# Key-value products in a PSUM bank, and one bank in place of two for the gate chunks

### What is the reference?

```python
def step(S, inp):                       # attention, one token after the other
    qt, kt, vt, ft = inp
    S = exp(ft)[..., None, None] * S + kt[..., :, None] * vt[..., None, :]
    o = einsum('bhk,bhkv->bhv', qt, S)
    return (S, o)
...
h = einsum('td,edh->eth', xf, W0) + b0[:, None, :]            # experts
g = silu(einsum('td,edh->eth', xf, W1) + b1[:, None, :])
y = einsum('eth,ehd->etd', h * g, W2) + b2[:, None, :]
out = einsum('te,etd->td', combine, y)
...
xn = layernorm(x)
x = x + attention(xn) + experts(xn)
```

### What was edited?

The key-value product is written into PSUM bank 2 in place of an SBUF tile with two halves, and the scan reads it there. It now has one buffer and not two, so a product waits for the scan of the one before, and it stands behind the scan and the expert work of its step on VectorE, no longer ahead of them. The bank comes from the expert chunks: the gate product has bank 0 alone (before banks 0 and 2 by turns), so TensorE starts it when ScalarE has read the chunk before; the hidden product has banks 1 and 3 by turns, as before.

```diff
-        g_ps, h_ps = ([bank[2 * (c % 2) + i] for c in range(HC)] for i in range(2))
+        g_ps, h_ps = [bank[0]] * HC, [bank[1 + 2 * (c % 2)] for c in range(HC)]
+        kv_ps = bank[2]
...
-        kv = sb("kv", [P, 2, UNIT], to=late)
...
-                wait(dve, state_ready, at - 1)
-                dve.tensor_tensor(kv[:, v % 2], v_wide[:, v], k_cur[:, par], mul).then_inc(kv_ready, 1)
+                wait(dve, state_ready, at)
+                dve.tensor_tensor(kv_ps[:, :], v_wide[:, v], k_cur[:, par], mul).then_inc(kv_ready, 1)
...
-                dve.tensor_tensor_scan(state[:, v % 2], decay[:, par], kv[:, v % 2], 0.0, mul, add
+                dve.tensor_tensor_scan(state[:, v % 2], decay[:, par], kv_ps[:, :], 0.0, mul, add
                                        ).then_inc(state_ready, 1)
...
                     if full:
+                        scan(u, par, v)
+                    if c == 1:
+                        bias_here(u, q)
+                    block_part(2 * u + q, q, c, first and q == 0)
+                    if full:
                         if v + 1 < HD:
                             kv_product(u, par, v + 1)
                         elif more:
                             kv_product(u + 1, 1 - par, 0)
-                        scan(u, par, v)
-                    if c == 1:
-                        bias_here(u, q)
-                    block_part(2 * u + q, q, c, first and q == 0)
...
-                for i, out_ps, freed, signal in ((1, g_ps[c], gated_ready, g_done), (0, h_ps[c], hidden_ready, h_done)):
+                for i, out_ps, freed, count, signal in ((1, g_ps[c], gated_ready, n, g_done),
+                                                        (0, h_ps[c], hidden_ready, n - 1, h_done)):
                     first = HID * i + P * c
-                    wait(pe, freed, n - 1)
+                    wait(pe, freed, count)
```

### Where does the old version spend its time?

How to read it: one execution, slowest core, us unless ns; L and a number is a source line. 1 busy time by engine, 2 the same in 40 slices (tenths; PEclk the granted TensorE clock), 3 DMA queues, 4 the chain that set the end, 5 groups by cost and what they waited for, 6 DMA issues and landing times. The chain is left out here.

```text
span 829.7 us, 13090 instructions
## 1 busy us (share of the span) xinstructions
PE 615.3 (74%) x3363; PEld 457.1 (55%) x3364; DVE 596.6 (72%) x1089; ACT 360.2 (43%) x812; POOL 498.0 (60%) x352
## 2 busy tenths in 40 slices
PE   4345666553799879989888778797988878878950
PEld 3223422222577757767566656576866656656840
DVE  7555489681889978898798885878888879773310
ACT  3232447661325444643445434355354543542520
POOL 2323500003268777677777868778777786787884
PEclk9995669895799979999999998889999999999895
DMA  4267529615798877797787886859788687665543
GB/s 125 91 227 253 186 95 289 218 38 153 228 263 214 210 217 183 189 283 168 190 220 180 240 209 142 234 123 274 162 212 232 158 240 192 136 155 130 128 85 31
DMA packets 102780, 151.54 MB, mean 183 GB/s; under 512 B 16610, under 2 KB 62804, under 8 KB 96852
## 3 DMA queue, kind: packets, MB, share of 16 engines
q1 hardware_dynamic: 64084, 118.45, 45.9%
q0 software_dynamic: 34048, 24.24, 20.2%
q10 hardware_dynamic: 4608, 8.39, 2.7%
HBM read 115.10 MB, written 40.13 MB: 187 GB/s over the span
## 5 line engine op out<-in xcount | busy, mean ns | idle before, releaser
L615 POOL DMA_INDIRECT out_rows<-y_rows,tokens_out x144 | 262.2, 1821 | 59.4 <-issue 40.2
L603 POOL DMA_INDIRECT slot_rows<-xn_dram,tokens_in x152 | 178.8, 1176 | 156.2 <-issue 135.8
L772 ACT ACTIVATE gated<-psum,bias_cur 128x512 f32<-128x512 f32 x144 | 99.2, 689 | 224.4 <-PE psum L1221 223.8
L1372 PE MATMUL psum<-w_cur,hidden 128*128 128x128 f32 x1152 | 157.4, 292 | 0.0
L1116 DVE TENSOR_TENSOR_SCAN state<-decay,kv 128x512 f32<-128x512 f32 x128 | 156.1, 1219 | 0.1
L1087 DVE SCALAR_TENSOR_TENSOR hidden<-psum,bias_cur,gated 128x512 f32<-128x512 f32 x144 | 106.3, 738 | 63.2 <-ACT gated L772 56.2
L1372 PEld LDWEIGHTS psum<-w_cur,hidden 128*128 128x128 f32 x1152 | 148.7, 202 | 0.1
L1219 PE MATMUL psum<-xs_hi,w_cur 128*128 128x512 f32 x288 | 125.4, 436 | 5.6 <-issue 3.5
L1220 PE MATMUL psum<-xs_lo,w_cur 128*128 128x512 f32 x288 | 116.2, 403 | 0.0
L1221 PE MATMUL psum<-xs_hi,w_cur 128*128 128x512 f32 x288 | 116.0, 403 | 0.0
L1107 DVE TENSOR_TENSOR kv<-v_wide,k_cur 128x512 f32<-128x512 f32 x128 | 87.6, 684 | 4.9 <-DVE k_cur L1099 2.4
(11 more groups left out here) (149 smaller groups left out, 883.0 us busy)
## 6 DMA issues: line engine op xcount, KB each, us to landing
w_cur<-w_dram SPq DMA_DIRECT2D x37, 1024.0 KB
v_wide<-v_dram SPq DMA_DIRECT2D x128, 256.0 KB, 5.4
w_cur<-in_w SPq DMA_DIRECT2D x37, 256.0 KB
w_dram<-w_cur SPq DMA_DIRECT2D x8, 1024.0 KB, 4.9
xn_dram<-xn_all SPq DMA_DIRECT2D x16, 272.0 KB, 5.0
x_rows<-in_x SPq DMA_DIRECT2D x16, 256.0 KB, 3.1
w_raw<-in_w SPq DMA_DIRECT2D x16, 256.0 KB, 5.3
k_dram<-k_cur ACTq DMA_DIRECT2D x16, 256.0 KB, 2.3
```

What stands on the lines that cost most here:

```text
L603: pool.indirect_dma_start(slot_rows[:, q, s], None, xn_dram, bass.IndirectOffsetOnAxis(tokens_in[:, q, s:s + 1], 0)).then_inc(rows_in[q], 16)
L615: pool.indirect_dma_start(out, bass.IndirectOffsetOnAxis(tokens_out[:, q, s:s + 1], 0), y_rows[:, q, s], None, compute_op=ALU.add).then_in ...
L772: act.activation(gated[:, c % 2], g_ps[c][:, :], ACT.Silu, bias=bias_cur[:, q, HC + c:HC + c + 1]).then_inc(gated_ready, 1)
L1372: ins = pe.matmul(rows_ps, hidden[:, q, c, P * s:P * s + P], w2_cur[:, q, c], start=False, stop=(c == HC - 1))
```

### How long did it take before?

| what | value |
|---|---|
| median of three runs | 828.52 us |
| profiled execution, its own time / its span | 831.39 / 829.7 us |
| busy: PE, VectorE, ScalarE, GpSimd | 74%, 72%, 43%, 60% |
| L1116 scan, VectorE, 128x512 from two SBUF tiles | x128, mean 1219 ns |
| L1107 key-value product, VectorE | x128, mean 684 ns |
| L1125 product with the queries, VectorE | x128, mean 683 ns |
| L1087 hide, VectorE (one operand from PSUM) | x144, mean 738 ns |
| L615 indirect DMA of results, GpSimd | x144, mean 1821 ns |
| L603 indirect DMA of rows, GpSimd | x152, mean 1176 ns |
| L772 gate, ScalarE | x144, mean 689 ns |
| L1219 to L1221, one matmul of a 512-column product | mean 403 to 436 ns, pipelined |
| granted clock from 300 to 500 us, and from 500 to 700 us | 0.95, 0.94 |

### What was expected?

The prediction took GpSimd to set the pace where attention and experts run together. TensorE's gain of 35 us less 6 for the gate bank made about 29 us, so 800 us, with a range of 781 to 819.

### Did it help?

New time over old: 0.9527, so faster.

The changed kernel takes 788.19 us (median of four runs, 784.70 to 792.18) against 828.17 us (823.97 to 829.54): ratio 0.9527, 95% interval 0.947 to 0.9584. That is 40 us less, where 29 us were forecast. Times are medians of all runs, but a ratio leaves out runs more than 1.5% above the fastest of the same kernel, so it can differ from the quotient of two medians, above all in the series of the first four experiments, where the kernel before took 815.8 to 836.8 us (25 runs, median 829.8).

What follows compares the result with a forecast made beforehand.

Steps and rivals of the forecast that it cites:

- GpSimd sets the pace before the change: Where attention and experts run together, about 230 to 730 us: GpSimd waited once in 400 us, TensorE 27.8 us for rows.
- The main cause: VectorE's two-SBUF work stretches GpSimd's indirect DMAs; the change takes the scan, 1.22 of 2.59 us a step, out of it.
- GpSimd's saving: Two thirds of the stretch on GpSimd's indirect DMAs was estimated to go, 40 us.
- 65 us of stretch: About 0.25 us on some 256 of GpSimd's indirect DMAs, beside VectorE's two-SBUF work.
- TensorE could not follow all the way: Freed of its waits for fetched rows, TensorE gains only 27.8 us in 400, 35 us in 500.
- The gate bank: ScalarE's late gate delays TensorE's down product some 0.6 us in each of 16 units, up to 10 us; 6 in the sum.
- what the order gives back: Hide comes 0.7 us earlier in each step, returning a part of the gate bank's cost.
- The way to the other side: The scan goes on blocking GpSimd with one operand in PSUM; only the gate bank's waits are left: 836 us, slower 0.10.

Runs made afterwards that it cites:

- the first four experiments: Product back in SBUF (changed kernel), 819.82 us; scan reading constant SBUF (changed kernel), 820.64 us; order alone (kernel before), 819.11 us; gate bank alone (kernel before), 823.74 us.

### Why was the prediction right, and where its sum was short?

**That GpSimd sets the pace before the change: right.** With one result DMA in four left out of GpSimd's work, the kernel before fell from 829 to 772.7 us. With 13,000 instructions and TensorE the busiest engine (74%), this was to be seen only from the waits: in 400 us GpSimd waited once for another engine, for 1.8 us, while TensorE waited for rows. What the prediction left unsaid is that GpSimd also waited 29.2 us there for its own result DMAs to land, before it stored the attention's rows.

**The main cause: the scan with two SBUF operands held GpSimd's indirect DMAs up, and with one operand in PSUM it doesn't. Right.** When the scan alone was made to read an SBUF tile again, with order, bank and the product's destination as changed, the kernel took 820.6 us and not 788.2: 32 of the 40 us. DMAs that started beside a scan took 1.41 us (fetch) and 2.07 us (result) before, 0.99 and 1.59 us after, as beside an instruction that reads PSUM (0.97 and 1.57). The Trainium skill says it as a rule: the page "SBUF — State Buffer", section "Who interferes with whom", has a VectorE instruction with two SBUF inputs contend with a GpSimd instruction that reads SBUF, and one with at most one SBUF input, outside the 2-port perf modes, not at all. The indirect DMAs here read their row numbers from an SBUF tile, and the traces agree on both counts: 1.41 us beside the scan with two, 0.99 us beside the scan with one.

**GpSimd's saving, forecast at 40 us: right in size, by a share that was guessed.** The prediction counted 65 us of stretch and took two thirds of it away, though it gave the scan only 1.22 of 2.59 us of the two-SBUF work, 47%. The two groups of indirect DMAs fell by 41.5 us, from 441.0 to 399.5. Of these the scan's source gave 30.4 us (429.9 with the product and the scan's operand back in SBUF), which is 47% of 65. The other 11 us came with the new order and the bank, for which the prediction put nothing on GpSimd. So the scan's share was near the 47%, and that 40 fitted was in part luck. The trace before shows a part of what the 47% leaves out: twelve DMAs that started beside a key-value product were held through the scan behind it too, about 12 us in all, and with the order alone changed one was. The products with two SBUF operands still stretch the DMAs (1.33 and 1.80 us).

**That TensorE could not follow all the way, 35 us at most: this is the first term that was mis-sized.** It allowed TensorE only the time that it waited for rows, scaled to 500 us. But the kernel fell by 40 us for GpSimd's 41.5, and by 32 us for the 30.4 us of the scan's source alone, so no such limit showed. The kernel before went down by 56 us when one result DMA in four was left out, so the room was larger than 35. The traces show what such a sum over one wait leaves out. The waits for rows themselves, by the matmuls' rows, were 29.9 us between 222 and 740 us before and 4.8 us in the same part after, so they gave 25 us. TensorE's matmuls took less time: 441.1 us busy in that part before and 433.7 us after, for the same products, with a granted clock of 0.95 before and 0.98 after; that is 7.4 us. And after the last scan the kernel took 84.5 us and not 91.5. GpSimd had 64.6 us of instructions left there before and 58.7 us after, and most of that part of the chain before runs over GpSimd: 7.0 us, which the forecast left out.

The two stretches, before (first row) and after, with TensorE's matmuls, weight loads, VectorE, ScalarE, GpSimd, clock, DMA share and GB/s:

```profile
222.00:740.00 518.00, 441.06 (x2572) 342.36 (x2573) 434.59 (x723) 234.59 (x551) 387.65 (x253) 0.95 0.78 202
```

```profile
222.00:703.50 481.50, 433.65 (x2583) 336.69 (x2583) 437.72 (x724) 237.99 (x556) 351.64 (x257) 0.98 0.88 218
```

The length fell by 36.5 us; GpSimd's busy time fell by 36.0 us, TensorE's by 7.4 us and its idle time by 29.1 us.

**The gate bank, up to 10 us less what the order gives back, 6 us net: the delay was right, its price in time was the second term that was wrong.** ScalarE's table loads delay one gate in each unit, TensorE now waits for it before the next gate product, and both products then stand ahead of the down product. In one unit of the changed kernel (start us, length us):

```profile
461.30 0.67 ACT L772 ACTIVATE gated<-psum,bias_cur 128x512 f32<-128x512 f32 x1
...
462.02 0.50 PE L1220 MATMUL psum<-xs_hi,w_cur 128*128 128x512 f32 x1 [2.26 <-ACT gated L772]
...
463.53 0.22 PE L1372 MATMUL psum<-b_cur,pick 128*128 128x128 f32 x1
```

In the kernel before, the gate that ended at 406.44 was followed by

```profile
407.28 0.33 PE L1370 MATMUL psum<-b_cur,pick 128*128 128x128 f32 x1 [2.00 <-DVE hidden L1087]
```

The down product starts 1.56 us after the gate's end (461.97), before it was 0.84 us (406.44 to 407.28): 0.7 us later, where 0.6 were forecast. But while GpSimd set the pace no cost of it was to be measured: the bank alone gave a ratio of 0.9996 (0.9941 to 1.005, so at most 4 us), as its wait replaced one for `hidden`. It counts only where GpSimd is out of the way: with one result DMA in four left out of both, the changed kernel is 5.1 us behind the kernel before. The order alone gained about 1% (0.9876, 0.978 to 0.9971), and with the bank 0.6% (0.9939, 0.9887 to 0.9991). So order and bank together, forecast to cost 6 us, gained 1 to 9 us. Those 6 us and the 5 us by which 35 was short of 40 are the 11 us between the forecast and the result. That the order gains because fewer DMAs are held through a product and a scan in a row (twelve before, one with the order alone) is not shown: with the bank alone, in the old order, there were four, and the time did not fall.

**The way to the other side, a scan that goes on blocking: did not happen.** With the scan alone reading SBUF in the new arrangement the kernel took 820.6 us, so it would not have been slower than before either; the forecast of 836 us for it counted the bank's cost as if TensorE set the pace.

### What carries over to other kernels?

Where GpSimd issues many indirect DMAs beside a busy VectorE, sort their lengths by what VectorE was doing when they started. If the long ones started beside instructions with two SBUF operands, these hold them up, and moving one operand to PSUM, of the longest such instruction first, can take that away; here it cost VectorE nothing (scan 1221 ns against 1219). Look for the engine that waits for none, and not for the busiest one, before deciding what such a saving is worth. To find how far a kernel falls when that engine is relieved, leave some of its work out and measure: here that gave 56 us, where a sum over the other engine's waits had given 35.

### What did the runs show of the hardware?

- An instruction of VectorE that multiplies two SBUF tiles holds up an indirect DMA of GpSimd even if it writes to PSUM: in the changed kernel 1.33 us for a fetch (17 of them) and 1.83 us for a result DMA (24) that start beside the product into PSUM, against 0.97 and 1.57 us beside an instruction that reads PSUM.
- An indirect DMA is held for about what is left of such an instruction when it starts, less 0.1 to 0.2 us: with 0.13 us of a scan left a fetch took 1.02 us, with 1.09 us left 1.98 us. Where the scan stood right behind a product of the same kind, some were held through both (2.59 us for a fetch).
- The scan costs VectorE the same from either source: median 1221 ns with an operand in PSUM, 1219 ns without. The product takes 690 ns into PSUM and 684 ns into SBUF.
- In the changed kernel TensorE waited 2.2 to 2.4 us for the late gate fourteen times between 240 and 703 us. Eleven times the first matmul behind the wait took 0.47 to 0.50 us, three times 0.79 to 0.80 us. After the same wait of 2.26 us the granted clock was 0.55 in the first stretch below, near the lower level of 1.2 GHz, and 1.00, or 2.4 GHz, in the second, so a wait of the same length doesn't always cost the clock.

```profile
430.00:432.00 2.00, 1.74 (x4) 1.45 (x5) 2.00 (x4) 1.34 (x6) 1.70 (x2) 0.55 1.04 261
462.00:464.00 2.00, 1.98 (x11) 1.70 (x12) 1.95 (x4) 1.87 (x7) 1.70 (x2) 1.00 1.08 292
```
